# Three blocks of row-tiled TensorE work put side by side, and another way to the norm of the feed-forward part

### What does this kernel compute?

```python
x = x + tanh(g_xattn) * cross_attention(layernorm(x), ctx)          # 16 x 128 x 128
y = layernorm(x)
for l in range(2):                                                 # 8 heads of 64
    h = shift_token(y); q, k, v = split(h @ wqkv[l])
    q, k = rotary_xpos(l2norm(q) * qs, l2norm(k) * ks)
    y = y + local_attention(q, k, v) @ wo[l]
    h = shift_token(y)
    h = (h - mean(h)) / sqrt(var(h) + 1e-5) * lg + lb
    a, g = split(h @ w1[l] + b1)
    y = y + (a * gelu(g)) @ w2[l] + b2
x = x + tanh(g_ffn) * y
```

### Which lines change?

The three row-tiled blocks now stand together at the head of a step, with the items of softmax weights and of q, k shifted by a step; the orders of ScalarE, VectorE and GpSimd and the bank assignments follow. The norm's centring is folded into w1, its statistics are taken by VectorE on transposed tokens, and 1/std comes back by transposes of a broadcast column. TensorE's order:

```diff
             def step(n, at, on):
+                if on(0):
+                    weights_T(at(0), n)
+                if on(2):
+                    scores_(at(2), n)
+                if on(3):
+                    rows_T(at(3), n)
+                if on(0):
+                    attend(at(0))
...
+                if on(1):
+                    project_v(at(1), n)
                 if on(5):
                     project_q(at(5), n)
-                if (G := in_step(n, 6)) is not None:
-                    hidden(G, 0, n)
...
                 if (G := in_step(n, 4, GROUPS - 1)) is not None:
-                    deviation(G)
+                    tokens_of_h(G)
+                if (G := in_step(n, 5, GROUPS - 1)) is not None:
+                    rstd_rows(G)
                 if on(0):
                     out_proj(at(0))
-                if on(1):
-                    weights_T(at(1))
...
                 if on(5):
                     project_k(at(5), n)
...
-                if on(2):
-                    project_v(at(2), n)
...
                 if (G := in_step(n, 6)) is not None:
+                    hidden(G, 0, n)
+                    hidden(G, 1, n)
+                    hidden(G, 2, n)
+                    back(G, 0)
                     back(G, 1)
-                if on(3):
-                    scores_(at(3))
-                if on(4):
-                    rows_T(at(4), n)
```

The waits on the banks and the new norm:

```diff
             def project_q(m, n):
...
+                if m.i > 1:
+                    pe.wait_ge(rT_ready, m.i - 1)
+                elif m.i > 0:
+                    pe.wait_ge(tq_done, m.i)
+                qkv(m, 0, QB)
...
-                row_tiles(lambda c: cs[m.j][:, c * 128:(c + 1) * 128], TQ, rT_ps)
+                row_tiles(lambda c: cs[m.j][:, c * 128:(c + 1) * 128], QB, rT_ps)
...
+            def tokens_of_h(G):
...
+                for i in range(GB):
+                    last = tr(ps[:, FB, i * N:(i + 1) * N], xs[:, g * GB + i, 0:N], idn)
+                last.then_inc(hT_ps, 1)
+
+            def rstd_rows(G):
+
+                pe.wait_ge(rh_ready, G + 1)
+                for i in range(GB):
+                    last = tr(ps[:, FB, i * N:(i + 1) * N], rh[:, i:i + 1].to_broadcast([N, D]), idn)
+                last.then_inc(rT_row_ps, 1)
...
+            def h_statistics(G):
+
+                dve.wait_ge(hT_ps, G + 1)
+                for i in range(GB):
+                    V.bn_stats(hst[:, i, :], ps[:, FB, i * N:(i + 1) * N]).then_inc(h_stats, 1)
+                apart(V, h_stats, GB * G + GB, 6)
+                for i in range(GB):
+                    V.bn_aggr(hmv[:, i, :], hst[:, i, :]).then_inc(h_moments, 1)
```

More of the change, by code:

```diff
@@ L112, in build @@
         cen = sb("cen", [128, 128])
+        cen_g = sb("cen_g", [128, DEPTH, 128])
         epst = sb("epst", [128, 1])
@@ L162, in build @@
         oT = sb2("oT", [128, PAIRS, N])
-        dsq, lnl, rstd = (sb(n, [D, GB * N]) for n in ("dsq", "lnl", "rstd"))
+        hst, hmv = sb("hst", [N, GB, 6]), sb("hmv", [N, GB, 2])
+        lnh, rh = sb("lnh", [N, GB]), sb("rh", [N, GB])
         gl = sb("gl", [128, 3, 512])
@@ L174, in build @@
         QB, KB, FB, TQ, TK, SA, SB, OB = range(8)
-        HA, HG = (TQ, QB, TQ), (TK, KB, TK)
-        TA, TG, TF = (TQ, QB, SA), (TK, KB, SB), (OB, FB)
+        HA, HG = (TQ, SA, QB), (TK, SB, KB)
+        TA, TG, TF = (SA, QB, TQ), (SB, KB, TK), (OB, FB)
         Y = slice(0, N)
@@ L375, in step @@
                     normed(1)
-                if n == -9:
+                if n == -11:
                     bias_gated()
-                if (g := x_at(n, 8)) is not None:
+                if (g := x_at(n, 10)) is not None:
                     add_bias(g)
-                if n == -8:
+                if n == -10:
                     context_in(2)
@@ L384, in step @@
                     normed(3)
-                    scaled_w1()
-                if (G := group_at(n, 7)) is not None:
-                    normed_h(G)
-                if on(3):
[L389 to L397, removed]
+                if on(4):
+                    clamped(at(4))
+                if on(1):
+                    normalise(at(1), 0)
+                if on(4):
+                    unit_k(at(4))
+                if on(1):
+                    normalise(at(1), 1)
+                if on(5):
+                    rotate(at(5), 0)
+                    rotate(at(5), 1)
+            pipeline(step, -13, ITEMS)
         @block.tensor
@@ L516, in x_scores @@
                 if g == 0:
-                    unread(10)
+                    centred_w1()
+                    unread(2)
             def probs_T(g):
@@ L539, in out_T @@
                 if g == NG - 1:
-                    pe.wait_ge(lnl_done, 1)
+                    pe.wait_ge(hn_ready, 1)
                 for i in range(GB):
@@ L555, in bias_products, with centred_w1 @@
                 last.then_inc(b1_ps, 1)
+            def centred_w1():
+                pe.wait_ge(ld_w1, 16)
+                pe.wait_ge(cen_ready, DEPTH)
+                pe.wait_ge(set_out, 4)
+                pe.wait_ge(bob_sum, 1)
+                for l in range(DEPTH):
+                    for s in range(2):
+                        mm(ps[:, (SA, SB, TQ, TK)[2 * l + s], 0:HID], cen_g[:, l, :], w1_raw[:, l, s * HID:(s + 1) * HID],
+                           start=True, stop=True).then_inc(w1_ps, 1)
             def constants_out():
@@ L559, in constants_out @@
                 pe.wait_ge(bob_sum, 1)
+                pe.wait_ge(layer_w1, 2 * DEPTH)
                 pe.wait_ge(ld_wqkv[0], 16)
@@ L573, in hidden @@
                     pe.wait_ge(hn_ready, G + 1)
-                    pe.wait_ge(layer_w1, layer + 1)
+                    pe.wait_ge(v_ready, min(n + 2, ITEMS))
+                    pe.wait_ge(pt_ready, n + 1)
+                elif c == 1:
+                    pe.wait_ge(nm_done[0], min(n + 3, ITEMS))
+                    pe.wait_ge(nm_done[1], min(n + 3, ITEMS))
+                else:
                     pe.wait_ge(rT_ready, min(n + 4, ITEMS))
-                    pe.wait_ge(v_ready, min(n + 2, ITEMS))
-                elif c == 1:
                     pe.wait_ge(tq_done, min(n + 6, ITEMS))
[L579 to L585, removed]
+                    pe.wait_ge(tk_done, min(n + 6, ITEMS))
                 mm(ps[0:m, HA[c], :], w1g[:, layer, o:o + m], hg, start=True, stop=True)
@@ L597, in tail_value @@
                 elif c == 0:
+                    pe.wait_ge(nm_done[0], ITEMS)
+                    pe.wait_ge(nm_done[1], ITEMS)
+                elif c == 1:
                     pe.wait_ge(rT_ready, ITEMS)
[L599 to L602, removed]
                 else:
@@ L627, in tail_rows @@
                 pe.wait_ge(st_ready, 2 * (G - TAIL) + 2)
-                pe.wait_ge(lnl_done, GROUPS)
+                if G > TAIL:
+                    pe.wait_ge(hn_ready, GROUPS)
                 for i in range(GB):
@@ L673, in scores_, with weights_T @@
                 last.then_inc(s_ps, 1)
[L675 to L681, removed]
+            def weights_T(m, n):
+                pe.wait_ge(v_ready, m.i + 1)
+                if (G := in_step(n, 7)) is not None:
+                    pe.wait_ge(u_ready[0], G + 1)
                 pe.wait_ge(pn_ready[0], m.i + 1)
                 pe.wait_ge(pn_ready[1], m.i + 1)
-                row_tiles(lambda c: pp[m.j][:, c // PAIRS, c % PAIRS, :], SA, pt_ps)
+                row_tiles(lambda c: pp[m.j][:, c // PAIRS, c % PAIRS, :], TQ, pt_ps)
             def attend(m):
@@ L705, in out_proj @@
                 last.then_inc(y_ps, 1)
-            def deviation(G):
+            def tokens_of_h(G):
                 g = G % NG
                 pe.wait_ge(x_upd, 2 * GB * (G + 1))
-                if G > 0:
+                if G == 0:
+                    pe.wait_ge(x_res, NG * GB)
+                elif G < GROUPS - 1:
                     pe.wait_ge(f_upd, 2 * G + 2)
                 else:
-                    pe.wait_ge(x_res, NG * GB)
-                mm(quad(ps[:, FB, :]), cen[:], xs[:, g * GB:(g + 1) * GB, 0:N], start=True, stop=True).then_inc(dev_ps, 1)
-            def tail_deviation(G):
-                g = G % NG
-                pe.wait_ge(x_upd, 2 * GB * (G + 1))
[L720 to L730, removed]
+                    pe.wait_ge(ot_ready, NG - 2)
+                for i in range(GB):
[6 more added lines that the diff above has]
+                last.then_inc(rT_row_ps, 1)
             def final_T(g):
@@ L735, in final_T @@
                 if g < NG - 1:
-                    pe.wait_ge(lnl_done, NG + g + 2)
+                    pe.wait_ge(hn_ready, NG + g + 2)
                 for i in range(GB):
@@ L798, in tail_step @@
                 if n == ITEMS - 2:
+                    weights_T(at(0), n)
                     attend(at(0))
+                    tail_value(G, 0)
+                    project_v(at(1), n)
                     out_proj(at(0))
-                    weights_T(at(1))
```

(147 more changed lines are left out.)

96 lines of the change are left out of this document (22 added, 74 removed).

### What did one profiled run look like?

The page is one execution under the profiler, slowest core; times in us unless marked ns, Lnnn a source line. Parts: engine busy times, 40 slices in busy tenths (PEclk is TensorE's granted clock), DMA queues, the critical chain, the costliest instruction groups (busy, mean ns, idle before and its releaser), DMA issues.

```text
span 380.0 us, 8962 instructions
## 1 busy us (share of the span) xinstructions
PE 357.8 (94%) x3014; PEld 233.0 (61%) x3014; DVE 285.1 (75%) x1098; ACT 317.9 (84%) x914; POOL 220.2 (58%) x232
## 2 busy tenths in 40 slices
PE   6987699998999999999999999999999999998896
PEld 5875375676765466656665565657665666475554
DVE  3666897997999579777987697869785978574343
ACT  3356488999989899989999899989998999799561
POOL 1576748667758466755776477737682778164110
PEclk9699898999999999999999999999999999999999
DMA  7900000000000000000000000000000000000001
GB/s 238 346 16 1 2 1 1 2 3 3 2 2 2 2 0 2 3 0 2 2 3 1 2 3 1 2 1 3 2 2 0 3 2 0 29 3 0 29 0 57
DMA packets 2546, 7.30 MB, mean 19 GB/s; under 512 B 413, under 2 KB 653, under 8 KB 2501
## 3 DMA queue, kind: packets, MB, share of 16 engines
q1 hardware_dynamic: 1701, 4.41, 3.4%
q10 hardware_dynamic: 720, 1.99, 1.6%
q0 software_dynamic: 80, 0.33, 0.3%
HBM read 5.68 MB, written 1.05 MB: 18 GB/s over the span
## 4 chain that ended last, share of the span: by engine, by line
PE 63%; ACT 21%; DVE 3%; POOL 2%; issue 2%; DVEq 0%; ACTq 0%; POOLq 0%
PE ps L423 18%; ACT pp L928 7%; PE ps L645 7%; PE ps L704 7%; PE ps L672 6%; PE ps L697 5%; PE ps L586 5%; PE ps L621 4%; PE ps L587 4%; ACT rT L942 2%; ACT vv L947 2%; PE ps L714 2%; ACT oT L938 2%; ACT sqr L847 2%; ACT pT L933 2%
## 5 line engine op out<-in xcount | busy, mean ns | idle before, releaser
L423 PE MATMUL ps<-wqkv_raw,xs 128*128 128x512 f32 x192 | 101.7, 632 | 4.0 <-DVE sn L1156 4.0
L928 ACT ACTIVATE pp<-pp,nm 128x128 f32<-128x128 f32 x256 | 99.1, 394 | 0.0
L348 POOL TENSOR_TENSOR cs<-cs,sn 128x512 f32<-128x512 f32 x64 | 81.5, 1274 | 8.2 <-DVE sn L1156 7.6
L341 POOL TENSOR_TENSOR pp<-pp,pri 128x512 f32<-128x512 f32 x64 | 66.5, 1039 | 20.6 <-DVE pri L1179 19.9
L1172 DVE CUSTOM_DVE_ANT_0 pp<-ps,tb,rr 128x128 f32<-128x128 f32 x256 | 74.4, 348 | 0.6
L1153 DVE TENSOR_TENSOR cs<-ps,ctab 128x512 f32<-128x512 f32 x64 | 44.0, 688 | 13.8 <-ACT sqr L847 13.5
L360 POOL TENSOR_SCALAR ssc<-ss 128x16 f32<-128x16 f32 x32 | 7.8, 244 | 79.9 <-DVE ss L1164 79.9
L928 ACT ACTIVATION_READ_ACCUMULATOR pp<-pp,nm 128x1 f32 x256 | 49.6, 194 | 0.0
L423 PEld LDWEIGHTS ps<-wqkv_raw,xs 128*128 128x128 f32 x192 | 31.4, 191 | 29.2 <-issue 23.1
L672 PEld LDWEIGHTS ps<-rT 64*128 64x128 f32 x512 | 31.8, 191 | 23.4 <-issue 23.4
L1164 DVE TENSOR_REDUCE ss<-sqr 128x16 f32<-128x1024 f32 x32 | 38.5, 1203 | 10.1 <-ACT sqr L847 9.9
(11 more groups left out here) (143 smaller groups left out, 587.7 us busy)
## 6 DMA issues: line engine op xcount, KB each, us to landing
wqkv_raw<-in_wqkv_dram SPq DMA_DIRECT2D x2, 768.0 KB, 15.5
out_dram<-shared SPq DMA_DIRECT2D x4, 256.0 KB, 2.3
w_raw<-in_w_dram ACTq DMA_DIRECT2D x1, 682.0 KB, 8.6
xt<-in_x_dram SPq DMA_DIRECT2D x2, 256.0 KB, 7.0
wo_raw<-in_wo_dram ACTq DMA_DIRECT2D x1, 512.0 KB, 10.9
xt<-in_x_dram SPq DMA_DIRECT2D x1, 512.0 KB, 12.1
w_raw<-in_w_dram ACTq DMA_DIRECT2D x1, 384.0 KB, 14.2
ct<-in_ctx_dram SPq DMA_DIRECT2D x2, 180.0 KB, 7.8
```

Of the source, the lines that this page charges most:

```text
L341: T(pp[m.j][:, a, :, :], pp[m.j][:, a, :, :], pri[m.j][:, a * 4:a * 4 + 4].unsqueeze(2).to_broadcast([128, PAIRS, 128]), ALU.mult).then_in ...
L348: T(cs[m.j][:, part], cs[m.j][:, part], sn[m.j][:, part], ALU.add).then_inc((aq_done, ak_done)[s], 1)
L423: mm(ps[:, bank, :], xs[:, m.b, 0:N], wqkv_raw[:, m.layer, part * INNER:(part + 1) * INNER], start=True, stop=True).then_inc((q_ps, k_ps, ...
L928: A(pp[m.j][:, a, c, :], pp[m.j][:, a, c, :], ACT.Exp, bias=nm[m.j][:, a * 4 + c:a * 4 + c + 1], scale=-1.0, accum_out=psum_[m.j][:, a * 4 ...
```

### How long did it take before?

| what | value |
|---|---|
| median of three runs | 381.65 us |
| span of the profiled execution | 380.0 us |
| TensorE busy | 357.8 us (94%) |
| ScalarE busy | 317.9 us (84%) |
| VectorE busy | 285.1 us (75%) |
| GpSimd busy | 220.2 us (58%) |
| busy from 180 to 220 us, of 40: TensorE, ScalarE, VectorE, GpSimd | 39.64, 36.98, 32.11, 25.54 us |
| one group's period, from `attend` at 175.72 to `attend` at 214.65 | 38.93 us |
| start of one plain step's `scores_` to the next (190.94 to 198.65) | 7.71 us |
| the same over the step with the feed-forward matmuls (198.65 to 213.06) | 14.41 us |
| in the chain of waits: `rows_T` right behind `scores_`; `deviation` matmul | 0.49; 0.86 us |
| granted TensorE clock from 60 us on | 1.00 |

### What was predicted before the run?

TensorE was taken to bound the kernel before, and a loop through ScalarE to lengthen each step after. The sum was 381.6 + 11 + 14 - 4 = 402.6 us, stated as 402, 8 times in 10 between 386 and 413.

### Did it help?

Run time went up by 13.4%.

The changed kernel takes 432.0 us (median of four runs, 429.96 to 434.38) against 381.3 us for the kernel before: a ratio of 1.134, 95% interval 1.128 to 1.139. It is 50.7 us slower. The profiled execution is the slowest of the four, with a mean granted clock of 0.957 where the others have 0.964 to 0.976.

What follows compares the result with a forecast made beforehand.

Steps and rivals of the forecast that it cites:

- the loop: In each step, a chain of dependent work through ScalarE between copies of the softmax weights: 8.4 us with hand-overs against 7.4.
- Row-tiled blocks together save 0.35 us an item: Softmax-weight transposes and four matmul records behind them, on TensorE: cheaper next to other row-tiled work, 12 us in all.
- The norm saves 0.8 us a group, 6 in all: In the norm, eight short transposes replace two matmuls of 0.86 us on TensorE: estimated 0.8 us a group, 6 us in all.
- The plain loop is 8.4 us with hand-overs, a plain step 8.6: Steps without feed-forward matmuls: pieces from one softmax-weight copy to the next sum to 8.0 us, 8.4 with hand-overs; step 8.6.
- Some 28 other steps cost 0.5 us each, 14 us: Steps other than the six with feed-forward work: each 0.5 us longer by the ScalarE chain, adding 14 us.
- Six feed-forward steps cost 1.9 us each, 11 us: Steps with feed-forward matmuls, gelu and table load: 16.2 us against 14.4, adding 11 us over six.
- Start and tail give back 4 us: At the start and in the tail of the kernel, the shorter norm gives back an estimated 4 us.
- The clock: TensorE's granted clock over the whole kernel: the prediction has no term for it and adds nothing to the sum.
- strongest way to the other side: Whole kernel: unseen slack, TensorE stays gapless, savings of 18 us count fully, 364 us; faster by over 0.3% had chance 0.17.

### Why was the prediction wrong?

It said 402 us, in a range of 386 to 413, and slower with a chance of 0.80. The kernel is slower, at 432.0: the direction and the loop were right, the sum was 30 us short.

The main cause of the measured outcome is the order of the steps. With the new norm alone in the old order the kernel took 382.7 us; the new order adds the other 49.3. The new order with the old norm was not run, so this holds what the norm costs inside the new order. The order ties each step into a ring: the copy of the softmax weights on ScalarE is needed in the same step in which they are transposed, four exponentials and the copy of q and k follow on ScalarE, the q and k projections can start only behind that copy as they use its PSUM banks, and the square of k, four more exponentials and the next copy stand behind the k projection. The old order had a step of slack at these places. The ring is there in the chain of waits, 8.89 us long, in a step where TensorE is busy for 6.71 and ScalarE for 7.45 us. In the step behind the feed-forward step the chain comes to the k projection another way, from `attend` through the v and q projections and 0.86 us of feed-forward work, in 8.84 us; in the step with the norm's statistics it goes through VectorE, in 9.81 us. At full clock a group of four items takes 44.2 us instead of 38.9.

The sum by stretches: the span grew by 52.6 us where the prediction had 21. From the first item's `attend` to the seventh's it grew by 13.0 us, of which the clock can have 3.4; from there to the 28th item's by 32.1 us, of which six feed-forward steps have 12.3, the other fifteen 15.1 and two falls of the clock behind feed-forward steps 4.7; the start and the end have 7.5 us, where the prediction had a gain of 4.

Point by point:

- *Row-tiled blocks together save 0.35 us an item.* Right, at about 0.3. Before, a step without a wait took 7.98 us (175.72 to 183.70) with 0.86 of feed-forward work in it, so 7.1 us. The changed kernel has no such step without a wait; in the kernel with GpSimd's and ScalarE's orders moved and ten extra matmuls ahead of `attend`, a feed-forward step ran without a wait from `attend` at 311.43 to the extra work at 325.07, 13.64 us with eight feed-forward matmuls of 0.86, so 6.8 us. TensorE had spare time in the steps, so it bought nothing. The Trainium skill, page "TensorEngine Tiling (Array Packing)", Key Properties, says that changing the tiling mode drains the engine; the trace agrees in that the same transposes took 0.64 us by themselves and 0.49 next to row-tiled work.
- *The norm saves 0.8 us a group, 6 in all.* The size of the work was right (0.44 us for four transposes, 0.86 for a matmul), the saving was not. With the norm alone in the old order the time rose by 1.3 us: ScalarE waits 1.23 us for VectorE's statistics, and TensorE waits 0.85 for ScalarE.
- *The plain loop is 8.4 us with hand-overs, a plain step 8.6.* Mis-sized, and this is the step that failed first. The steps took 8.84, 9.81 and 8.98 us, 27.6 instead of 25.8. The loop itself was right: without `rstd_rows` its pieces sum to 8.45 us. Missing were the two sets of four transposes of the new norm, 0.44 us inside the loop in each of two steps, and in one of these 0.93 us more in which ScalarE waits for VectorE's moments and takes the logarithm and the exponential, all ahead of its exponentials (from its square of k to the first of them 1.42 us, against 0.49 in the next step); in the third step 0.86 us of feed-forward work stands in TensorE's list ahead of the k projection. A second ring of about the same length ran through GpSimd, where the scaling of k (`unit_k`) stands ahead of that of the softmax weights (`normalise`) and waits for ScalarE's lengths; TensorE waited 23.4 us for it. The prediction had only the ring through ScalarE. The two ran level: moving `unit_k` away alone took the time to 440.8 us, moving the exponentials behind the two copies alone to 434.3, both together to 436.4. With both moved the step of 8.98 us took 8.42 at full clock, and that of 8.84 us stayed: a third ring, from `attend` through TensorE's list to the k projection, the square, the exponentials and the copy, is then the longest.
- *Some 28 other steps cost 0.5 us each, 14 us.* Off by a factor of two and more. Between items 6 and 27 a step without feed-forward work costs (27.6 - 24.5) / 3 = 1.0 us more, and between items 0 and 6, where the cross-attention of later batches is still in the lists, 13.0 / 6 = 2.2 us. The prediction had no row of that stretch.
- *Six feed-forward steps cost 1.9 us each, 11 us.* Nearly right: 16.57 - 14.41 = 2.2 us. With the exponentials put ahead of the gelus, on top of the two moves, this step fell from 16.18 to 15.30 us and the time from 436.4 to 424.7.
- *Start and tail give back 4 us.* Wrong in sign: the start costs 3.0 us, the stretch from item 27 to the end 4.5.
- *The clock.* The prediction put it at nothing, and it is the second cause. Before, the granted clock was 1.00 from 70 us to the end. In the changed kernel it falls behind two of the five 2.47 us stands that a full group follows: the step behind them takes 11.9 us, at a mean of 0.71, and 10.5 us instead of 8.84. In all it is up to 8.6 us in the profiled execution, the slowest of four. It is a cost of its own: with ten useless matmuls in the 2.47 us stand and no wait of another engine changed, the kernel with both moves fell from 436.4 to 427.4 us, in three of four executions; the fourth took 436.6. It also explains why the kernel with both moves was slower than the changed one though its span without the clock's loss is 6.4 us less. The Trainium skill, page "TensorE: Matmul & The Clock Gate", Part 1, says that "the default state is throttled, and activity releases the throttle". By that rule stands can bring the clock down and work in them can hold it up, and the trace agrees, with 3.34 us behind the empty stand and 1.98 behind the filled one for the same four records.

The prediction's strongest way to the other side, 364 us by a loop with slack and a TensorE without gaps, is refuted by the ring in the chain of waits.

What stays open: even with all three orders changed (GpSimd's, and ScalarE's twice) the kernel takes 424.7 us. Of the remaining 43 us, 11 at most are the clock's. By stretches the first six items have 12.1 us and the next 21 have 24.1; at full clock a group takes 8.84 + 9.92 + 8.42 + 15.30 = 42.5 us, still 3.6 more than before. I put that down to the ring from `attend` through TensorE's list and to VectorE's statistics, but neither was tested by itself, nor was the changed kernel run with work in its stands.

### What carries over to other kernels?

When work is regrouped to make the busiest engine cheaper, first draw the ring: start at one copy, follow what needs it and what stands behind that in each engine's list, until the same copy of the next step, and sum it up, with everything that each engine's list has between its pieces. If the ring is longer than the busiest engine's work per step, the saving is worth nothing. Then look for a second ring of like length, through every engine, since cutting one alone shows no gain; and price the granted clock for each stand of TensorE that the new order makes.

### What did the runs show of the hardware?

- The same stand of 2.47 us did not always bring the clock down. In the changed kernel the step behind it took 8.84 or 8.85 us in three of the five full groups and 11.9 and 10.5 in the others; with GpSimd's order changed it took over 10.3 in all five. How far the clock falls thus depends on more than the length of that one stand, and a move that takes 23 us of short waits away can lose more to the clock than it gains.
- In the feed-forward step a table load takes 1.28 us on ScalarE and begins 0.02 us after the gelu's end; the next exponential begins 0.01 us behind it. The Trainium skill, page "ScalarE: Activation LUTs", section "What ACT_TABLE_LOAD costs", has about 1283 ns for the load and about 1380 ns of drain with it. The trace agrees with the first number; for the second it has no more than the 0.02 and 0.01 us around the load.
